# Post-norm transformer layer on eight cores: row bias and residual by adding transfers, down weights loaded at another place, finer waits before the down products

### Which function is being tuned?

```python
x = _layernorm(x + attention(x, Wq, bq, Wk, bk, Wv, bv, causal) @ Wo + bo)
h = silu(x @ (w_gate / 127).T) * (x @ (w_up / 127).T)
x = _layernorm(x + h @ (w_down / 127).T)
```

### What does the change do?

The bias is no longer held in a tile of its own and added by GpSimd. For each block of rows a transfer from the SyncE queue writes the bias, already repeated over 128 rows in memory, to a buffer, and a second transfer from the GpSimd queue adds the block's rows of x to it. There are 12 buffers in place of two, most in space of `xT`; blocks 12 to 15 reuse buffers 3 to 6. Projections of keys, queries and values are spread over the steps up to 486 in place of 480, and the row blocks begin at step 488 in place of 486. The six loads of the down weights stood behind the gate and up loads 4 to 9 and the 16th normalised block; now three stand right at the end of attention, and three between gate and up loads 4 to 7. The down products waited at their start for every gated tile of their half; now for the last tile of the first 512 rows, and at their fifth block for that of the second 512.

```diff
--- before.py
+++ after.py
@@ -163,9 +163,9 @@
             for i in range(16):
                 units.append((68 * (2 * a - 2) + 2 if a > 1 else 0,
                               self.block_tiles[8 * a + i // 4][0] // 2 * 2 + 2, ('V', a, i)))
-        self._spread(out, sorted(units, key=lambda x: x[1]), range(38, 480, 2))
-        self._spread(out, [], range(480, 486, 2))
-        self._spread(out, [(0, 544, u) for u in rows(range(7))], range(486, 544, 2))
+        self._spread(out, sorted(units, key=lambda x: x[1]), range(38, 486, 2))
+        self._spread(out, [], range(486, 488, 2))
+        self._spread(out, [(0, 544, u) for u in rows(range(7))], range(488, 544, 2))
         assert self.next_out == 31
         return out
 
@@ -304,11 +304,13 @@
     wq_sb = place('wq_sb', 153, [128, 2, NEC, 128], BF16)
     wk_sb = place('wk_sb', 157, [128, 2, NEC, 128], BF16)
     wv_sb = place('wv_sb', 161, [128, 2, NEC, 256], BF16)
-    xq_sb = place('xq_sb', 161, [128, 2, EMB], F32)
+
+
+    xq_sb = [place(f'xq_sb{i}', kb, [128, EMB], F32)
+             for i, kb in enumerate((161, 165, 185, 194, 200, 64, 68, 72, 76, 60, 56, 52))]
     PT = place('PT', 169, [128, NSLOT, 2, 512], BF16)
     o_nat = place('o_nat', 192, [128, 2, 4, 128], BF16)
     gs = place('gs', 198, [128, 2, 512], BF16)
-    bo_sb = place('bo_sb', 202, [128, EMB], F32)
     ident = place('ident_sb', 206, [128, 128], BF16)
     mask_sb = place('mask_sb', 206.25, [128, 128], BF16)
     rec = place('rec', 206.5, [128, 2, 2, 2], F32)
@@ -334,6 +336,10 @@
 
         return (hc + 8) % NHC
 
+    def xq_slot(qt):
+
+        return qt if qt < 12 else qt - 9
+
     plan = Plan()
     ntile = len(plan.tiles)
 
@@ -341,7 +347,6 @@
         return es.enter_context(nc.semaphore(name))
 
     sem_const = sem('sem_const')
-    sem_bo = sem('sem_bo')
     sem_preset = sem('sem_preset')
     sem_x0 = [sem(f'sem_x0{i}') for i in range(4)]
     sem_xin = [None] + [sem(f'sem_xin{i}') for i in range(1, 8)]
@@ -351,7 +356,8 @@
     sem_wo = sem('sem_wo')
     sem_wgu = [sem(f'sem_wgu{i}') for i in range(4)]
     sem_wd = sem('sem_wd')
-    sem_xq = [sem(f'sem_xq{i}') for i in range(2)]
+    sem_bo = [sem(f'sem_bo{i}') for i in range(12)]
+    sem_xq = [sem(f'sem_xq{i}') for i in range(12)]
     sem_unit = sem('sem_unit')
     sem_ev = sem('sem_ev')
     sem_s = sem('sem_s')
@@ -360,7 +366,6 @@
     sem_pv = sem('sem_pv')
     sem_rec = [sem(f'sem_rec{i}') for i in range(2)]
     sem_o = [sem(f'sem_o{i}') for i in range(2)]
-    sem_xqb = sem('sem_xqb')
     sem_bn = sem('sem_bn')
     sem_mv = sem('sem_mv')
     sem_ln = sem('sem_ln')
@@ -378,16 +383,18 @@
         def _(sp):
             for name, dst in consts:
                 sp.dma_start(dst[:], d[name]).then_inc(sem_const, 16)
-            sp.wait_ge(sem_xin[7], 16)
-            sp.dma_start(bo_sb[:], d['bo']).then_inc(sem_bo, 16)
+
             for qt in range(16):
                 if qt < 2:
 
                     sp.wait_ge(sem_unit, plan.done('V', 3, 15))
-                else:
-                    sp.wait_ge(sem_ev, plan.done('W', qt - 2, 1))
-                sp.dma_start(xq_sb[:, qt % 2], d['xq'][qt * 128:(qt + 1) * 128]).then_inc(
-                    sem_xq[qt % 2], 16)
+                elif qt == 5:
+
+                    sp.wait_ge(sem_unit, plan.done('K', 7, 7))
+                    sp.wait_ge(sem_unit, plan.done('Q', 7, 3))
+                elif qt >= 12:
+                    sp.wait_ge(sem_ev, plan.done('W', xq_slot(qt), 1))
+                sp.dma_start(xq_sb[xq_slot(qt)][:], d['bo']).then_inc(sem_bo[xq_slot(qt)], 16)
             for j in range(16):
                 sp.wait_ge(sem_n, 16 + j + 1)
                 sp.dma_start(y[j * 128:(j + 1) * 128], y2[:, j % NY2]).then_inc(sem_y[j % NY2], 16)
@@ -412,9 +419,11 @@
             def load_x(b):
                 pool.dma_start(xT[:, :, b * 512:(b + 1) * 512], d['x'][b]).then_inc(sem_xin[b], 16)
 
-            def add_bias(qt):
-                pool.wait_ge(sem_xq[qt % 2], 16 * (qt // 2 + 1))
-                pool.tensor_add(xq_sb[:, qt % 2], xq_sb[:, qt % 2], bo_sb[:]).then_inc(sem_xqb, 1)
+            def add_rows(qt):
+                slot = xq_slot(qt)
+                pool.wait_ge(sem_bo[slot], 16 * (qt // 12 + 1))
+                pool.dma_start(xq_sb[slot][:], d['xq'][qt * 128:(qt + 1) * 128],
+                               accum_op=ALU.add).then_inc(sem_xq[slot], 16)
 
             def load_gu(i):
 
@@ -449,29 +458,30 @@
 
             pool.wait_ge(sem_pv, plan.block_tiles[4 * 5 + 3][-1] + 1)
             pool.dma_start(wo_sb[:], d['wo']).then_inc(sem_wo, 16)
-            pool.wait_ge(sem_bo, 16)
-            add_bias(0)
-            add_bias(1)
+            for qt in range(5):
+                add_rows(qt)
 
             pool.wait_ge(sem_unit, plan.done('K', 7, 7))
             pool.wait_ge(sem_unit, plan.done('Q', 7, 3))
             for i in range(4):
                 load_gu(i)
-            for qt in range(2, 12):
-                add_bias(qt)
-            for i in range(4, 8):
-                load_gu(i)
-                add_bias(i + 8)
-            load_gu(8)
-            load_gu(9)
+            for qt in range(5, 16):
+                add_rows(qt)
+
+            def load_wd(c):
+                pool.dma_start(wd_sb[:, 4 * c:4 * c + 4], d['wd'][:, 4 * c:4 * c + 4]).then_inc(sem_wd, 16)
+
 
             pool.wait_ge(sem_pv, ntile)
-            pool.wait_ge(sem_n, 16)
-            for c in range(6):
-                pool.dma_start(wd_sb[:, 4 * c:4 * c + 4],
-                               d['wd'][:, 4 * c:4 * c + 4]).then_inc(sem_wd, 16)
-                load_gu(10 + c)
-            for i in range(16, 2 * NHC):
+            for c in range(3):
+                load_wd(c)
+
+            pool.wait_ge(sem_unit, plan.done('O', 31))
+            load_gu(4)
+            for c in range(3, 6):
+                load_wd(c)
+                load_gu(2 + c)
+            for i in range(8, 2 * NHC):
                 load_gu(i)
 
         @block.tensor
@@ -541,9 +551,12 @@
 
             def down(unit, ps):
                 _, qt, half = unit
-                if qt % 8 == 0 and half == 0:
-                    pe.wait_ge(sem_h, 48 * (qt // 8 + 1))
+                if qt == 0 and half == 0:
                     pe.wait_ge(sem_wd, 16 * 6)
+                if qt % 4 == 0 and half == 0:
+
+                    last = ((qt // 8 + 1) * NHC - 1, qt % 8 // 4)
+                    pe.wait_ge(sem_h, plan.waves.index(last) + 1)
                 for hc in range(NHC):
                     inst = pe.matmul(ps[:], hT[:, hslot(hc), (qt % 8) * 128:(qt % 8 + 1) * 128],
                                      wd_sb[:, hc, half * 512:(half + 1) * 512],
@@ -705,11 +718,11 @@
                 _, qt, half = unit
                 cols = slice(half * 512, (half + 1) * 512)
                 if half == 0:
-                    dve.wait_ge(sem_xqb, qt + 1)
+                    dve.wait_ge(sem_xq[xq_slot(qt)], 16 * (qt // 12 + 1))
                     if qt >= 2:
 
                         dve.wait_ge(sem_n, qt - 1)
-                dve.tensor_add(y1[:, qt % 2, cols], ps[:], xq_sb[:, qt % 2, cols]).then_inc(sem_ev, 1)
+                dve.tensor_add(y1[:, qt % 2, cols], ps[:], xq_sb[xq_slot(qt)][:, cols]).then_inc(sem_ev, 1)
                 dve.wait_ge(sem_ev, no + 1)
                 statistics(y1[:, qt % 2, cols], half, qt)
```

### What does the profiler show before the change?

One profiled execution on the slowest core, in us unless ns is written; L12 is line 12 of the kernel. 1 busy time (PEld: TensorE's weight loads), 2 busy tenths in 40 slices (PEclk: granted clock), 3 DMA queues, 4 the chain that ended last, 5 costly groups with the idle time before them and its releaser, 6 DMA issues.

```text
span 1244.2 us, 26842 instructions; the slowest of 8 cores (1235.6 to 1244.2 us)
## 1 busy us (share of the span) xinstructions
PE 1191.0 (96%) x10240; PEld 646.2 (52%) x10240; DVE 422.1 (34%) x880; ACT 627.8 (50%) x727; POOL 113.2 (9%) x157
## 2 busy tenths in 40 slices
PE   5999999999999999999998999989999999999997
PEld 2665566655666556665555444434444444444443
DVE  1432433234333243243355764221233322222233
ACT  0478888888888888877888444111100111111000
POOL 4000000000000000001112323211100011110000
PEclk9999999999999999999999999999999999999999
DMA  9951100021001010041241144995511154542011
GB/s 136 156 86 19 19 2 2 2 36 19 2 3 18 2 18 2 2 69 36 30 92 52 52 102 69 163 173 88 85 35 51 68 79 74 79 74 35 17 51 68
DMA packets 31674, 67.35 MB, mean 54 GB/s; under 512 B 3392, under 2 KB 11584, under 8 KB 30656
## 3 DMA queue, kind: packets, MB, share of 16 engines
q0 software_dynamic: 26080, 48.24, 25.2%
q1 hardware_dynamic: 5472, 17.38, 4.1%
HBM read 105.46 MB, written 8.39 MB: 92 GB/s over the span
## 4 chain that ended last, share of the span: by engine, by line
PE 83%; issue 5%; DMA 4%; ACT 4%; DVE 3%; POOL 1%; ACTq 0%; DVEq 0%; POOLq 0%
PE ps_u L548 13%; PE ps_s L615 12%; PE ps_s L609 12%; PE ps_s L563 11%; PE ps_o L589 9%; PE ps_u L490 8%; PE ps_u L506 8%; PE ps_u L497 4%; ACT PT L653 4%; PE ps_u L519 3%; DMA xT<-x 3%; DMA wub<-wu 2%; DVE y L712 1%; DVE x L765 1%; DVE st L699 0%
## 5 line engine op out<-in xcount | busy, mean ns | idle before, releaser
L653 ACT ACTIVATE PT<-ps_s 128x1024 bf16<-128x1024 f32 x544 | 525.9, 1022 | 128.6 <-PE ps_s L563 126.8
L563 PE MATMUL ps_s<-Q2T,K2T 64*128 64x512 bf16 (+3 forms) x1280 | 189.3, 350 | 14.9 <-ACT PT L653 13.4
L589 PEld LDWEIGHTS ps_o<-V,PT 128*128 128x128 bf16 x4352 | 169.5, 98 | 48.4 <-issue 12.3
L589 PE MATMUL ps_o<-V,PT 128*128 128x65 bf16 x4352 | 181.1, 194 | 5.6 <-DVE PT L754 4.8
L609 PE MATMUL ps_s<-x1T,wgb 128*128 128x512 bf16 x768 | 182.0, 380 | 3.2 <-DMA wub<-wu 3.2
L615 PE MATMUL ps_s<-x1T,wub 128*128 128x512 bf16 x768 | 182.6, 381 | 0.0
L666 ACT ACTIVATE gs<-ps_s 128x512 bf16<-128x512 f32 x96 | 57.3, 597 | 245.3 <-PE ps_s L609 245.1
L548 PE MATMUL ps_u<-wd_sb,hT 128*128 128x512 bf16 x768 | 166.1, 379 | 2.2 <-DVE hT L775 2.2
L775 DVE TENSOR_TENSOR hT<-ps_s,gs 128x512 bf16<-128x512 f32 x96 | 66.4, 692 | 244.4 <-PE ps_s L615 238.5
L490 PE MATMUL ps_u<-xT,wk_sb 128*128 128x512 bf16 x512 | 133.3, 384 | 14.2 <-DMA xT<-x 14.2
L506 PE MATMUL ps_u<-wv_sb,xT 128*128 128x256 bf16 x1024 | 132.9, 277 | 2.3 <-DMA wv_sb<-wv 2.3
(11 more groups left out here) (40 smaller groups left out, 517.1 us busy)
## 6 DMA issues: line engine op xcount, KB each, us to landing
wgb<-wg POOLq DMA_DIRECT2D x48, 256.0 KB, 3.9
wub<-wu POOLq DMA_DIRECT2D x48, 256.0 KB, 4.8
xq_sb<-xq SPq DMA_DIRECT2D x16, 512.0 KB, 3.9
y<-y SPq DMA_DIRECT2D x16, 512.0 KB, 2.6
xT<-x POOLq DMA_DIRECT2D x7, 1024.0 KB, 37.7
wd_sb<-wd POOLq DMA_DIRECT2D x6, 1024.0 KB, 20.0
wk_sb<-wk POOLq DMA_DIRECT2D x8, 256.0 KB, 5.3
wv_sb<-wv POOLq DMA_DIRECT2D x4, 512.0 KB, 10.9
```

The source lines that it names most:

```text
L563: inst = pe.matmul(ps_s[g % 2][:, h, c0:c0 + n], K2T[r, p % 2, kc * 128:(kc + 1) * 128], Q2T[r, p % 2, (t + 1) * 512 - n:(t + 1) * 512], s ...
L589: inst = pe.matmul(ps_o[qt // 2][:, qt % 2, h, :], PT[:, g % NSLOT, h, c0 + 128 * i:c0 + 128 * i + 128], V2[:, (p // 2) % 2, kc, 2 * (p % ...
L653: act.activation(PT[:, no % NSLOT], ps_s[no % 2][:], AF.Exp, scale=SCALE).then_inc(sem_exp, 1)
```

### How fast was the old version?

| what | us |
|---|---|
| median of 3 runs | 1244.07 (1242.97 to 1245.0) |
| the profiled execution: its time | 1245.73 |
| the profiled execution: span of the slowest core (core 0) | 1244.2 |
| spans of cores 1 to 7 | 1238.7, 1236.7, 1241.7, 1235.6, 1241.2, 1242.9, 1236.7 |
| TensorE matmul busy (PE) | 1191.0 (96%) |
| ScalarE busy (ACT) | 627.8 (50%) |
| VectorE busy (DVE) | 422.1 (34%) |
| GpSimd busy (POOL) | 113.2 (9%) |

### Did it help?

The changed kernel takes 1229.96 us (median of 4 runs), the kernel before 1243.96 us beside it. One of its four runs took 1384.75 us with a lower granted clock on the cores of one die (0.83 to 0.86); the kernel before has such runs too, and every ratio here leaves them out.

A forecast was written before the change was run, and what follows sets the result against it. TensorE was taken to set the time, so only ending its waits helps: 5.0 + 2.2 + 0.8 = 8.0 us, from 1244.1 to 1236.1 us. Predicted 1236 us, range 1231 to 1242 us.

The forecast's parts named there:

- the price of the bias adds: GpSimd's 2.35 us bias add held VectorE 9.1 us in four waits, TensorE only 0.6 us; removing it counted 0.8 us.
- The stall behind the loads of the down weights: Feed-forward gate and up loads: TensorE waits 3.2 us, slower products cost 1.8 us; 5.0 us on core 0 would go.
- The two waits of 1.1 us before the down products: Each down stage's first product waits 1.1 us for the last gated tile, twice; waiting one wave earlier saves 2.2 us.
- The bound from another core: Core 1, with a small stall, spans 1238.7 us; less 2.2 it bounds the gain at 1236.5 us.
- Slack for the adding transfers: Row stage: rows of x land in 3.9 us and most buffers are free well ahead, so adding transfers have slack.
- a free hand in the spread of the filler: Filling units packed three steps later were claimed to cost little.

### Why the forecast of 1236 us was 6 us too high

The main cause of the measured gain is that GpSimd no longer adds the bias. With these adds alone put back the kernel took 1238.7 us where it takes 1229.6 us without them, 9.2 us; and the kernel before, with nothing but the adds left out, went from 1246.4 to 1236.8 us, 9.6 us. The other cause is the loads of the down weights and the finer waits: with both undone and the rest kept, the kernel took 1237.1 us, 7.5 us more. Both together make 16.7 us, and the whole difference in those runs was 16.8 us. The measured outcome of 14.0 us comes from separate runs, in which the kernel before was 2.4 us faster; why is not known, and without that the forecast would have been further off.

- The step that failed is the price of the bias adds. The forecast said that the 2.35 us adds held VectorE for 9.1 us in four waits but TensorE for only 0.6 us, and counted 0.8 us; 9.2 to 9.6 us were measured. It read only who waited for the *result* of an add. The cost lay in what VectorE was doing *while* an add ran: two mask multiplies of 0.2 us each took 2.5 us together beside GpSimd's add in the kernel before, TensorE then waited 2.16 us for the masked tile, and the next exponentials came late. On six of eight cores TensorE's granted clock fell to 1.2 GHz once after such a wait. The normalised rows were lengthened too, to a mean of 1469 ns in place of 803 ns. Attention and the row blocks together took 7.8 us longer on the slowest core, and with nothing but the adds left out both stages were as short as in the changed kernel. Attention lost most of it. With the adds put back but never waited for, the row blocks lost only about 1 us, where the kernel before lost 2 to 3 us; the rest may be the waits for the sum that the forecast did count. In the list of waits the main loss stood under the name of the masked tile (4.8 us of TensorE in three waits), not of GpSimd.
- The Trainium skill describes this, on the page "SBUF — State Buffer", section "Who interferes with whom": VectorE and GpSimd share one pair of ports as an exclusive lock, and an instruction with two SBUF inputs contends with a GpSimd instruction that reads SBUF, while one with at most one SBUF input, outside the two-port modes, does not. The trace agrees: the mask multiply reads two SBUF tiles and lasted up to 2368 ns (median 277, core 0) before the change and up to 294 after it, while the add of rows to a PSUM tile never took over 693 ns and the statistics of a row never over 696 ns. The normalising step reads one SBUF tile and was lengthened as well; no run here shows whether it used a two-port mode.
- The stall behind the loads of the down weights, 3.2 us of waits and 1.8 us of slower products: right. It is gone; it comes back with the old order of loads (2.3 + 3.0 us for the wave behind the gap, where 3.45 is normal). The forecast gave no reason for the slower products; the traces show the granted clock at 1.2 GHz behind the gap.
- The two waits of 1.1 us before the down products: right. The time from the first down product to the end went from 339.5 to 338.2 us, and no product waits for a last gated tile any more. Together with the stall the forecast had 7.2 us; 7.5 us were measured.
- The bound from another core, which had only a small stall (span of 1238.7 us, less 2.2 is 1236.5 us): wrong for the same reason. Every core made the adds and lost by them in attention (654.9 to 657.6 us by core before, 649.9 to 651.5 us after). It was no lower bound even without them, since three cores had spans of 1235.6 to 1236.7 us before the change. In the changed kernel all eight end within 1.5 us of each other, at 1226.5 to 1228.0 us.
- Slack for the adding transfers, and a free hand in the spread of the filler: right. The transfers land in 10.8 us in place of 3.9, and VectorE never waits for one; only GpSimd, which has nothing else to do then, waits for the bias to land. The kernel with the old spread took 1229.6 us.

### What carries over to other kernels?

Work on GpSimd whose result nobody waits for can still be on the path through VectorE: look for VectorE groups whose mean or longest time is far above their median, put them beside GpSimd's instructions in order of time, and price the GpSimd work by leaving it out once. An addition to something that is loaded anyway can be left to an adding transfer, if there are buffers enough to start it early: the slowest one here needed 25.9 us to land. Place large loads where no small load in the same queue is needed for longer than they last. Behind a wait of TensorE look at the granted clock too: products behind some waits ran at the lower level here.

### What did the runs show of the hardware?

- An add of 128 x 1024 float32 on GpSimd lasts 2.35 us, and VectorE's two-tile and normalising instructions are lengthened beside it: up to 2368 and 2955 ns in place of 0.3 and 0.8 us (core 0). Instructions that read PSUM, or one SBUF row for statistics, were not lengthened on any core.
- TensorE's granted clock fell from 2.4 to 1.2 GHz shortly after some of its waits, though not behind one of 2.16 us on core 0. Where it fell, five products of 128 x 512 then took 2.32 us in place of 1.25 (core 7), and a wave behind a wait of 2.7 us took 2.41 + 2.89 us in place of twice 1.73 (core 0).
- A transfer that adds 512 KB to SBUF landed in 3.3 to 25.9 us (core 0), often with the DMA engines full of other loads, and held GpSimd for 0.85 us at its issue, against 0.54 us for a loading and converting transfer. In the same kernel no mask multiply of core 5 took over 0.3 us.
- In the changed kernel the DMA engines were full from 620 to 660 us (share 1.04 and 1.05, over 200 GB/s, core 0), and TensorE waited for no load there; before, at a share of 1.04 too, an up load that was needed soon took 22.75 us to land among the large ones, and TensorE waited 2.7 us for it.
